# TensorE makes extra products of the identity with the normalised input, read by nobody, in a recurrent-attention kernel

### What is the reference?

```python
x = L0_attn_x                                   # (8, 1024, 128)
xn = _layernorm(x)
s = _L0_attn_ref(xn, ...); g = _silu(_L0_ffn_ref(xn, ...))      # layer 0
x = x + s * g
xn = _layernorm(x)                              # the xn of the change
# layer 1, attention, 8 heads of 128:
def step(S, inputs):
    q_t, k_t, v_t, g_t, b_t = inputs
    S = S * jnp.exp(g_t)[..., None]
    kv = jnp.einsum('bhd,bhdv->bhv', k_t, S)
    delta = b_t[..., None] * (v_t - kv)
    S = S + k_t[..., None] * delta[:, :, None, :]
    o = jnp.einsum('bhd,bhdv->bhv', q_t, S)
    return (S, o)
# q, k, v = silu(short_conv(xn @ W.T)); out = rmsnorm(o) * w * sigmoid(gate); s = out @ Wo.T
# layer 1, ffn: four experts, 128 -> 512 -> 128, one chosen for each token
x = x + s * _silu(_L1_ffn_ref(xn, ...))
```

### What was edited?

A new step multiplies the 128x128 identity with 256 columns of xn, in float32, into the first half of the PSUM bank that the X steps write. Nobody reads the result there: the next X writes over it. `H<l><letter>` waits until the copy of level l out of that bank is made (level 8: a GELU of the last experts), `j<n><letter>` until GELU n is; the letter only tells them apart. There are 3 in each of the 7 turns, 8 in the last turn and 3 in the fill, 32 in all.

```diff
--- before.py
+++ after.py
@@ -129,9 +129,9 @@
 
 
 TURN = {
-    "pe": """L1a -C0d -C0s L1b -C1r +Pa -C1d Va -C1s -C2r X1 -C2d L2a -C2s -C3r +Pk G1 -C3d L2b L3a -C3s -C4r
-        -C4d -C4s L3b -C5r X2 -C5d Vb -C5s +Pq -C6r L4a -C6d G2 -C6s L4b -C7r L5a -C7d X3 Pg -Oa -Ob
-        G3 +Pv L5b X4 L6a G4 L6b -Na X5 -Nb G5 +M0 +L0a +M2 +L0b -Wa -Wb X6 Ka Kb G6 +M4""".split(),
+    "pe": """L1a -C0d -C0s L1b -C1r +Pa -C1d Va H0b -C1s -C2r X1 -C2d L2a -C2s -C3r +Pk G1 -C3d L2b L3a -C3s -C4r
+        -C4d H1c -C4s L3b -C5r X2 -C5d Vb -C5s +Pq -C6r L4a -C6d G2 -C6s L4b -C7r L5a -C7d X3 Pg -Oa
+        -Ob G3 +Pv L5b X4 L6a H4a G4 L6b -Na X5 -Nb G5 +M0 +L0a +M2 +L0b -Wa -Wb X6 Ka Kb G6 +M4""".split(),
     "act": """-C0d Sv e3 L1 -C1d +Ba +Ue -C2d +Ul X1 -C3d H +Pk Va -C4d L2 +F h4 -C5d L3 +Sk X2 Vb -C6d +Pq L4
         -C7d +Z X3 Pg -Oa +Sq e5 -Ob +Pv L5 X4 +Q L6a L6b -Na X5 -Nb h6 X6 Ka Kb G6""".split(),
     "dve": """-C0s -C1r G0 Y0 L0 -C1s -C2r L1 -C2s -C3r +E -C3s G1 -C4r +T01 -C4s +T02 -C5r +T03 L2 Y1 -C5s -C6r
@@ -140,20 +140,20 @@
     "pool": """L1a L1b L2a L2b L3a L3b L4a L4b L5a -Oa -Ob L5b L6a L6b +L0a +L0b +J""".split(),
 }
 FILL = {
-    "pe": """Pa u0 b u1 l0 u2 Pk d0 u3 d1 u4 l1 u5 u6 d2 u7 l2 Pq d3 d4 u8 d5 u9 d6 d7 d8 u10 u11 d9 u12 Pv d10
-        u13 d11 l3 u14 d12 u15 d13 d14 d15 M0 x L0a M2 L0b M4""".split(),
+    "pe": """Pa u0 b u1 l0 u2 Pk d0 u3 d1 u4 l1 u5 u6 d2 u7 l2 j5c Pq d3 d4 u8 d5 u9 d6 d7 d8 u10 u11 d9 u12 Pv
+        d10 u13 d11 l3 u14 d12 u15 d13 d14 j14c d15 M0 x L0a H0u M2 L0b M4""".split(),
     "act": """Ba Ue b Ul v0 v1 v2 m0 Pk v3 v4 e0 m1 F v5 v6 v7 Pq v8 w0 v9 h1 Sk m2 Sq v10 Z v11 Pv w1 Q v12 v13
         v14 m3 v15 h2 w2 w3 x""".split(),
     "dve": """E T01 T02 T03 T11 T12 T13 Sq D Dq T21 T22 T23 s0 b x M3 M4""".split(),
     "pool": """L0a L0b J x""".split(),
 }
 LAST = {
-    "pe": """-C0d -C0s -C1r L1a L1b -C1d -C1s -C2r -C2d X1 -C2s L2a -C3r -C3d -C3s L2b L3a -C4r G1 -C4d Va L3b
-        -C4s X2 -C5r L4a -C5d G2 -C5s L4b -C6r Vb -C6d X3 -C6s L5a z0 L5b -C7r G3 -C7d u16 Pg -Oa X4
-        -Ob G4 -Na u17 d16 -Nb u18 X5 L6a L6b u19 d17 G5 -Wa d18 u20 X6 -Wb Ka u21 Kb d19 u22 G6 d20
-        C0d d21 C0s z1 u23 C1r u24 C1d l4 C1s u25 C2r d22 C2d d23 C2s u26 C3r d24 C3d l5 C3s u27 l6
-        C4r u28 C4d d25 C4s u29 C5r u30 C5d d26 C5s d27 C6r d28 C6d u31 C6s d29 C7r l7 d30 C7d d31
-        Oa Ob Na Nb Wa Wb""".split(),
+    "pe": """-C0d H0a -C0s -C1r L1a L1b -C1d -C1s H0b -C2r -C2d X1 H1a -C2s L2a -C3r H1b -C3d H1c -C3s L2b L3a
+        -C4r G1 -C4d Va L3b -C4s X2 -C5r L4a -C5d G2 -C5s L4b -C6r Vb -C6d X3 -C6s L5a z0 L5b -C7r
+        G3 -C7d u16 Pg -Oa X4 -Ob G4 -Na u17 d16 -Nb u18 X5 L6a L6b u19 d17 G5 -Wa d18 u20 X6 -Wb Ka
+        u21 Kb d19 u22 G6 d20 C0d d21 C0s z1 u23 C1r u24 C1d l4 C1s u25 C2r d22 C2d d23 C2s u26 C3r
+        d24 C3d l5 C3s u27 l6 C4r u28 C4d d25 C4s u29 C5r u30 C5d d26 C5s d27 C6r d28 C6d u31 C6s
+        d29 C7r l7 d30 C7d d31 Oa Ob Na Nb H8a H8c H8d Wa Wb""".split(),
     "act": """-C0d L1 -C1d -C2d X1 H h7 -C3d L2 Sv -C4d Va y0 X2 L3 -C5d -C6d Vb X3 L4 -C7d Pg -Oa X4 z0 v16 -Ob
         L5 z1 v17 e8 -Na v18 L6a X5 v19 e9 L6b -Nb v20 Ka v21 X6 Kb w4 G6 v22 C0d v23 C1d v24 C2d
         v25 w5 m4 v26 C3d m5 v27 m6 C4d C5d v28 v29 C6d v30 v31 e10 m7 w6 C7d Oa w7 Ob Na Nb h11 y1""".split(),
@@ -439,7 +439,21 @@
                     for sem in (kcopy, qcopy, xcopy, tlast):
                         pe.wait_ge(sem, upto(sem, ITEMS - 1))
 
+            def keep_busy():
+
+
+                mm(b_inv[:, 0:256], ident, xn[:, 0:256])
+
             def step(s, i, p):
+                if s[0] == "j":
+                    pe.wait_ge(e_gelu, int(s[1:-1]) + 1)
+                    return keep_busy()
+                if s[0] == "H":
+                    l = int(s[1])
+                    pe.wait_ge(xcopy, upto(xcopy, i, min(l, LEVELS - 1)))
+                    if l >= LEVELS:
+                        pe.wait_ge(e_gelu, (27, 30)[l - LEVELS])
+                    return keep_busy()
                 if s[0] in "uvdwlmsxbz":
                     return experts(s[0], int(s[1:] or 0))
                 if s == "Pg":
```

### What did one profiled run look like?

How to read it: one execution, slowest core, us unless ns; L and a number is a source line. 1 busy time by engine, 2 the same in 40 slices (tenths; PEclk the granted TensorE clock), 3 DMA queues, 4 the chain that set the end, 5 groups by cost and what they waited for, 6 DMA issues and landing times.

```text
span 605.0 us, 21783 instructions; the slowest of 8 cores (592.3 to 605.0 us)
## 1 busy us (share of the span) xinstructions
PE 523.5 (87%) x9469; PEld 343.4 (57%) x9469; DVE 411.1 (68%) x680; ACT 373.6 (62%) x639; POOL 300.9 (50%) x333
## 2 busy tenths in 40 slices
PE   0787879956998899899899899989998997999994
PEld 0353334433576676676576666657665765866552
DVE  6989814676687788779768767876877783315136
ACT  3237858946457776775766767576756744347544
POOL 0000020059458768668857856785785676632001
PEclk9999979987589899899989979998988995589998
DMA  7800000000000000000000000000000005000000
GB/s 226 299 4 2 0 1 1 0 2 3 4 3 2 4 4 2 3 3 4 3 3 3 3 3 3 3 3 3 4 3 2 4 3 159 3 2 1 2 0 35
DMA packets 5375, 12.29 MB, mean 20 GB/s; under 512 B 480, under 2 KB 2592, under 8 KB 4896
## 3 DMA queue, kind: packets, MB, share of 16 engines
q1 hardware_dynamic: 5280, 10.89, 5.6%
HBM read 10.37 MB, written 0.52 MB: 18 GB/s over the span
## 4 chain that ended last, share of the span: by engine, by line
PE 55%; DVE 11%; ACT 9%; issue 8%; POOL 2%; DVEq 0%; ACTq 0%; SPq 0%; POOLq 0%
PE bank L395 41%; PE wide L395 12%; PE bank L400 2%; DVE aw L871 2%; DVE al L874 1%; ACT aw L766 1%; ACT at L690 1%; ACT L683 1%; DVE st L998 1%; ACT at L758 1%; ACT dl L796 1%; DVE ks L888 1%; DVE gm L958 1%; POOL kq L1075 1%; ACT cq L779 1%
## 5 line engine op out<-in xcount | busy, mean ns | idle before, releaser
L1075 POOL TENSOR_TENSOR kq<-kq,dec 128x512 f32<-128x512 f32 x96 | 114.8, 1196 | 71.1 <-PE bank L395 68.8
L395 PE MATMUL wide<-xn,packs 128*128 128x512 f32 x128 | 71.0, 683 | 4.1 <-SPq L109 2.9
L395 PE MATMUL bank<-kq,ks 128*32 128x32 f32 (+2 forms) x2944 | 68.0, 213 | 5.5 <-POOL ks L1078 4.8
L395 PEld LDWEIGHTS bank<-kq,ks 128*32 128x32 f32 (+1 forms) x2944 | 56.1, 123 | 23.5 <-issue 9.8
L1078 POOL TENSOR_TENSOR ks<-ks,dec 128x256 f32<-128x256 f32 x96 | 65.0, 677 | 0.0
L796 ACT ACTIVATE dl<-bank 128x128 f32<-128x128 f32 x64 | 17.8, 278 | 73.5 <-PE bank L395 73.4
L1063 POOL TENSOR_TENSOR o<-o,q 128x512 f32<-128x512 f32 x16 | 22.4, 1401 | 79.3 <-ACT o L801 79.3
L1075 POOL TENSOR_TENSOR kq<-kq,al 128x512 f32<-128x512 f32 x16 | 25.7, 1605 | 55.2 <-PE bank L395 55.2
L395 PEld LDWEIGHTS bank<-gm,akk 32*32 32x32 f32 (+1 forms) x2432 | 40.2, 122 | 16.3 <-issue 9.2
L998 DVE SCALAR_TENSOR_TENSOR st<-st,etot,bank 128x128 f32<-128x128 f32 x48 | 16.6, 347 | 44.2 <-PE bank L395 43.6
L395 PE MATMUL bank<-gm,akk 32*32 32x16 f32 (+2 forms) x2432 | 45.6, 195 | 1.1 <-issue 1.1
(11 more groups left out here) (268 smaller groups left out, 1294.9 us busy)
## 6 DMA issues: line engine op xcount, KB each, us to landing
packs<-in_packs SPq DMA_DIRECT2D x1, 2104.0 KB, 16.8
z_wab<-in_wab SPq DMA_DIRECT2D x1, 1152.0 KB, 11.1
kst<-in_w SPq DMA_DIRECT2D x1, 1024.0 KB, 13.7
vs<-in_w SPq DMA_DIRECT2D x1, 1024.0 KB, 15.5
z_x_tok<-in_x SPq DMA_DIRECT2D x2, 256.0 KB, 6.2
z_x_chan<-in_x_t SPq DMA_DIRECT2D x1, 512.0 KB, 10.0
at<-in_w SPq DMA_DIRECT2D x1, 512.0 KB, 4.4
cq<-in_w SPq DMA_DIRECT2D x1, 512.0 KB, 5.7
```

Source lines behind the costliest of these rows:

```text
L395: return nc.tensor.matmul(out, lhsT, rhs, start=start, stop=stop, **tile)
L1075: G.tensor_tensor(x, x, ahead[:, part].unsqueeze(1).unsqueeze(3).to_broadcast([P, 2, n // 2, h]), ALU.mult).then_inc(lup, 1)
```

### What were the times without the change?

| | before |
|---|---|
| median of 3 runs | 604.71 us (603.78 to 605.51) |
| the profiled execution, its own time | 606.84 us |
| its span, slowest core | 605.0 us (cores 592.3 to 605.0) |
| TensorE busy | 523.5 us, 87% |
| VectorE, ScalarE, GpSimd busy | 68%, 62%, 50% |
| TensorE on the chain that ended last | 55% |
| granted TensorE clock, mean by core | 0.911 to 0.928 of full |

### Did it help?

The kernel now needs 1.2% less time.

| | before | after |
|---|---|---|
| median | 605.11 us (603.78 to 608.86, 4 runs) | 599.43 us (595.72 to 599.68, 4 runs) |
| ratio after / before | | 0.9877, 95% interval 0.9833 to 0.992 |
| spans of the cores in the profiled execution | 592.3 to 605.0 us | 588.2 to 597.4 us |
| their mean | 598.8 us | 591.6 us |
| granted clock, mean by core | 0.911 to 0.928 | 0.950 to 0.966 |

The kernel became 1.2% faster.

The account below looks back on a forecast made before the run. The prediction took TensorE, busy nearly all the time in the turns and partly at its lower clock, to bound the kernel. 604.7 us plus 9 for added products minus 21 for regained clock gave 593 us, range 583 to 608.

Parts of the forecast that it names:

- 604.7 + 9 - 21: Whole kernel: 604.7 us before, plus 9 us of added products on the path, minus 21 us of clock gain, giving 593 us.
- the 21 us of gain: Whole kernel: 37 us fewer at TensorE's lower clock, at about 0.57 us each, were to be worth 21 us.
- The low stretches begin behind thin TensorE work: TensorE's lower-clock stretches were said to follow thin TensorE work, as the one at 501 us in the last turn does.
- The products put about 9 us on the path: Of 32 added products at about 0.5 us, 16 us in all, about 9 us were to lie on the path.
- 37 us of lower clock come back, 20 of them in the last turn, 8 in the first, 9 elsewhere: Lower-clock time regained: 20 of 33 us in the last turn, 8 in the first, 9 in other turns and fill.
- A microsecond at the lower clock costs 0.57 us: Price from cores 1 and 6: spans 12.7 us apart, with 107.7 against 85.3 us at the lower clock.
- The way in which it could have been slower: Filler of 0.5 us does not hold the clock, low stretches shift, busy TensorE pays the products: 612 us; slower had chance 0.22.

### Why the kernel got faster, and by less than was forecast

The forecast was 593 us (583 to 608), faster with 0.70; measured were 599.43 us against 605.11, ratio 0.9877. The direction was right, but the median fell by 5.7 us where 12 were forecast. Of the sum, 604.7 + 9 - 21, the 21 us of gain were too many. They were made of a time at the lower clock that came out larger than forecast and of a price for each microsecond of it that came out smaller, so that the two errors partly cancel. The account below is of the mean span of the eight cores in the profiled executions, which fell by 7.2 us, from 598.8 to 591.6.

**Main cause.** The extra products use the whole 128x128 array, and that keeps TensorE's granted clock at 2.4 GHz where it used to fall to 1.2. With the same products in the same places, behind the same waits, with the same 256 columns and the same 0.4 us a record, but on a 32x32 corner of the array, the kernel took 615.4 us, 1.3% slower than before the change, and each core spent 94.1 us at the lower clock (94.6 before, 45.7 with the full products). The mean span was 607.1 us there and 591.6 with the full products: 15.5 us is what the 48 us of returned clock are worth.

The page on TensorE of the Trainium skill (TensorE: Matmul & The Clock Gate, Part 1: The HAM clock gate) says that the clock has two states, set by how busy TensorE has lately been. The two levels agree with the trace, 1.00 and 0.50 in the stretches. Busy time alone does not explain this case. At one place of a turn, in the 10 us up to the point where the clock fell with the small products, TensorE was busy 8.45 us with them and 8.44 us with the full ones; in the 3 us behind it the clock was 0.50 and 1.00. The stretches of core 1 (TensorE is the first busy time, the clock stands before the DMA share), first with the small products, then with the full ones:
```profile
243.07:253.07 10.00, 8.45 (x251) 5.45 (x241) 7.81 (x12) 7.16 (x16) 6.84 (x9) 1.00 0.01 3
253.07:256.07 3.00, 3.00 (x73) 2.74 (x74) 3.00 (x5) 2.06 (x5) 2.49 (x4) 0.50 0.03 5
```
```profile
242.31:252.31 10.00, 8.44 (x260) 5.62 (x248) 7.89 (x13) 7.34 (x17) 7.11 (x9) 1.00 0.02 3
252.31:255.31 3.00, 2.76 (x76) 2.09 (x77) 3.00 (x5) 2.60 (x5) 2.59 (x5) 1.00 0.03 5
```
The small products also load a smaller identity (104 ns a load against 190). The loads are not what holds the clock: with the full identity loaded but only 16 columns multiplied, each core still spent 93.2 us at the lower clock.

**"The low stretches begin behind thin TensorE work": thin in what it uses of the array, not only in time.** Before the change TensorE of core 1 was busy 7.85 us in the 10 us up to the fall at this place. With small products it was busy 8.45 us and the fall came all the same.

**"The products put about 9 us on the path": right in size.** With the small products the lower-clock time is that of before, so the difference of the mean spans, 607.1 - 598.8 = 8.3 us, is the price of all 32. It is less exact than it looks: over all executions in the ratios (4 with the small products, 22 of the kernel before) it is 606.2 - 599.5 = 6.7 us. About half of it is not the columns: with 16 columns instead of 256, and no clock returned, the mean span was still 4.0 us above that of before (3.1 over all executions). The first product at a place is partly hidden: the second of the three in a turn stands in a wait of 0.37 us for a copy of the chunk chain, and the chain's next product follows the one before it after 0.86 us, as it did without (0.85). A second one right behind it is not: 1.28 us for three more a turn.

**"37 us of lower clock come back, 20 of them in the last turn, 8 in the first, 9 elsewhere": more came back, at other places.** It was 49 us: 20.3 in the last turn (34.9 to 14.6), as forecast; 25.2 in turns 2 to 7 (28.5 to 3.3); only 1.8 in the first turn and 1.6 in the fill. In the steady turns the fall had come once or twice a turn, and three full products are enough against it. In the first turn, which has no chunk chain of a head before it, they are not, and it gained no time.

**"A microsecond at the lower clock costs 0.57 us": the step that failed.** By the two kernels that differ in the array alone it is 15.5 us for 48.4 us, 0.32. The 0.57 was had by dividing the difference of two cores' spans before the change, 12.7 us, by that of their lower-clock times, 22.4 us. But one of the two was late before the clock had anything to do with it. Timeline of TensorE of the kernel before, in the layer ahead of the attention, core 6:
```profile
68.87 0.66 PE L1315 MATMUL z_bank<-square,z_hid 128*128 128x128 f32 x4 [1.17 <-DVE z_hid L1143]
```
and core 1:
```profile
71.95 0.66 PE L1315 MATMUL z_bank<-square,z_hid 128*128 128x128 f32 x4 [1.18 <-DVE z_hid L1143]
```
Core 1 is 3.1 us behind here, and from 24 to 74 us both had a clock of 1.00. Of this, 2.6 us stand already at TensorE's first product, which waits for a transfer (it starts at 11.72 us on core 1, at 9.13 on core 6). Without these 3.1 us the same division gives (12.7 - 3.1) / 22.4 = 0.43, so a pair of cores is a poor measure even then. Over the 176 core spans of 22 executions of the kernel before, a straight line through span against time at the lower clock (twice the missing share of the clock times the span) has a slope of 0.34 (0.24 to 0.40 in the other kernels, with 3 to 9 executions each).

That 15.5 less 8.3 gives the 7.2 us by which the mean span fell proves nothing, as all three come from the same three spans. An independent check is the slope of 0.34, which is from the kernel before alone. Over all executions in the ratios the time at the lower clock, taken the same way, fell from 92.9 to 50.5 us. At 0.34 that is worth an estimated 14.4 us; less the price of 6.7 it is 7.7 us, and the mean span fell from 599.5 to 591.8 us, by 7.7. That it meets the tenth is luck, given the spread of the slopes. The four executions of the full change were made earlier than the others, and a second chip gave the kernel before a mean span of 599.8 us (12 executions).

**Where it is earned.** In turns 5 to 7 a turn took 52.2 us before with one stretch of 3.4 us at the lower clock and 53.8 with two; after it is 50.8 with none (21 of 24 turns). In turns 3 and 4 a turn took 51.6 us before with one such stretch and takes 51.5 with none: price and gain cancel. Part of the difference between the two groups is not the clock. In turns 5 to 7 TensorE stood for 2.8 us a core before the change in pauses that the profile puts to no releaser, of up to 1.22 us and mostly ahead of the small products of the inverse. With the full products they come to 0.1 us, and with the small ones, which hold no clock, to less than 0.1 as well. In turns 2 to 4 they were 0.8 us before and 0.9 after. In the last turn it depends on how much is saved: the four cores whose lower clock there fell from 30 or more to at most 16 us took 99.0, 99.3, 99.5 and 102.0 us; the other four, with 20 to 22 us, took 103.4 to 105.6 us, no shorter than cores of the kernel before with 30 us (102.3 to 103.8). By an estimate the two sides nearly cancel there: ten microseconds less at the lower clock are worth 3.2 us at 0.32, and the eight products cost 3.4 us at 0.43 each. Kept alone, the turns' products lowered the mean span by 5.9 us (ratio 0.9911) and those of the last turn by 2.6 us (ratio 0.9928), each over all executions in its ratio.

**The way in which it could have been slower** (the clock is not held, products paid, 612 us) did not come true, but the kernel with the 32x32 products is just this case: 615.4 us. By the forecast's own terms it would have been 604.7 + 9 = 613.7.

**Left open.** What the pauses without a releaser are, and why extra products at these places end them in turns 5 to 7, is not settled. With the turns' products alone 1.1 us of them were left there. Whether the fill's three products are worth having is open as well: without them the fill ended 2.2 us earlier, but the ratio, 0.9854 (0.9785 to 0.9922), cannot be told from that of the full change. How much of the array, between 32x32 and 128x128, is needed was not tried.

### What carries over to other kernels?

Where the granted clock of TensorE falls in stretches in which it is nearly always busy, look at the shape of what it runs, not at its busy share alone: here a dummy product on the full array, placed in or near a short wait, held the clock, and a small one of the same length cost its time and held nothing. Put one, not two, at a place: here the first was partly hidden and the second paid in full. Price the clock by two kernels that differ in it alone, or by many executions of one kernel, not by two cores of one execution, which may have been apart before the clock ever fell.

### What did the runs show of the hardware?

In this kernel the granted clock answered to how much of the array the products use. A record of the products of 32x32 and of 128x128 with the same 256 columns takes about the same time (374 and 379 ns at the least), but the cores spent 94.1 us at the lower clock with the first and 45.7 us with the second. A microsecond at 1.2 GHz cost 0.32 us of this kernel's time over the whole. Two things that the profile shows go with this, though neither was tested by itself: TensorE is busy 87% of the span before and waits for other engines in part of the rest, and 64 products of 32x16 take 0.73 us at the full clock and 1.05 at the lower, 1.4 times and not twice as long.
